# One transfer for the matrix, an early matrix square, zeros in TensorE's waits, and a last state that is never formed

## The diff under test

- adj comes in one transfer of 256 KB, in place of two of 128 KB. x comes in two transfers of two graphs each, in place of four.
- The turned adj is made, copied and split in two halves, each in a PSUM bank of its own; the square (`power0`) is set ahead of the first graph's `turn0:0`.
- `wake` is 7 products on zeros in place of 10; 6 stand ahead of `power0` and 4 ahead of `hop0_a` of graph 0, in the bank that is then overwritten.
- For graph 3 the last state isn't formed: `kept` is turned and -0.25 of it added to x1 early, `lifted` is turned and half of it added later.
- Graph 3's peak and bias of the softmax are made for each tile of nodes alone. `warm` stands near the head of ScalarE's list. The lists of all engines are woven anew.

```diff
-WAKES = 10
+WAKES = 7
+KEEP = {'power0': 6, 'hop0_a': 4}
...
-    stats0:0 adj_lo norm0:0 stats0:1 adj_t_lo h0_lo:0 norm0:1 bias_lo stats0:2 stats0:3 power0_lo h0_lo:1 norm0:2
...
+    adj_t_lo:0.1 stats0:0 adj_lo adj_t_lo:0.0 norm0:0 stats0:1 h0_lo:0 power0_lo norm0:1 stats0:2 bias_lo stats0:3
+    h0_lo:1 norm0:2 norm0:3 x1:0 stats1:0 h0_lo:2 x1:1 h0_lo:3 stats1:1 norm1:0 gate_lo ht_lo:0.0 norm1:1 x1:2
...
+    variance:2 kept:3.4 lift:3.4 shift:2 inv_t0:1 x1_kept:3 values_t0:1 inv_t1:1 x2:3 values_t1:1 stats2:3
...
-    adj_hi adj_t_hi h0_hi:0 h0_turned:0 bias_hi power0_hi power0_copy h0_turned:1 hops0_a h0_hi:1 hops0_b h0_hi:2
...
+    adj_hi adj_t_hi:0.1 adj_t_hi:0.0 h0_hi:0 power0_hi power0_copy h0_turned:0 bias_hi h0_hi:1 h0_turned:1 hops0_a
+    hops0_b hops0:1 h0_turned:2 h0_hi:2 warm gate_hi h0_hi:3 hops0:2 power1_hi h1_hi:0 state0:0 state_hi:0.0
...
-    wake@0 turn_adj@3 turn0:0@0 power0@5 power0_rest hop0_a@3 turn0:1@2 hop0_a_low out0:0@0 power1@6 out0:1@3
...
+    wake@0 turn_adj:0.1@3 turn_adj:0.0@7 power0@2 power0_rest turn0:0@5 hop0_a@3 hop0_a_low power1@5 hop0_b@4
+    turn0:1@6 hop0:1@2 out0:0@1 hop0_low:1 out0_hops:0 turn0:2@4 out0:1@6 out0_hops:1 hop0:2@0 hop0_low:2 turn0:3@1
...
+    w4_low:3.4 column:2@0 w5:3.4@4 w34:3.4 u5:3.4 var:2@1 hop3:0@3 back_kept:3@7 row:2@0 back:3@5 turn3:0@2
...
-    pick var_eps0:0 rstd0:0 var_eps0:1 rstd0:1 cheb0 var_eps0:2 var_eps0:3 rstd0:2 rstd0:3 gate_sums var_eps1:0
...
+    var_eps0:0 rstd0:0 pick var_eps0:1 rstd0:1 cheb0 var_eps0:2 rstd0:2 var_eps0:3 rstd0:3 gate_sums var_eps1:0
...
-                for t in range(NT):
-                    sp.dma_start(adj_nat[:, t, :], adj[:, t * N:(t + 1) * N]).then_inc(adj_landed[t], 16)
-                sp.dma_start(x0[0], x[:, 0]).then_inc(x_landed[0], 16)
-                sp.dma_start(x0[1], x[:, 1]).then_inc(x_landed[1], 16)
+                sp.dma_start(adj_nat.rearrange("p t n -> p (t n)"), adj).then_inc(adj_landed, 16)
+                sp.dma_start(x0_all[:, 0:2, :], x[:, 0:2]).then_inc(x_landed[0], 16)
                 sp.dma_start(theta_raw[:], theta).then_inc(theta_landed, 16)
                 sp.wait_ge(bias_zero, 1)
                 sp.dma_start(bias_rows[0:LOW + 1, :], bias0).then_inc(bias_landed, 16)
-                for g in range(2, GRAPHS):
-                    sp.dma_start(x0[g], x[:, g]).then_inc(x_landed[g], 16)
+                sp.dma_start(x0_all[:, 2:4, :], x[:, 2:4]).then_inc(x_landed[1], 16)
...
-                    dve.wait_ge(adj_t_hi_set, 1)
-                    low_of(adj_tr_lo, bank("turn_adj").rearrange("p (t n) -> p t n", t=NT), adj_tr_hi, adj_t_lo_set)
+                    dve.wait_ge(adj_t_hi_set, at("adj_t_hi", 0, k))
+                    low_of(adj_tr_lo[:, k, :], bank("turn_adj", 0, k)[:, 0:N], adj_tr_hi[:, k, :], adj_t_lo_set)
...
+                def x1_kept(g, k):
+
+                    dve.wait_ge(back_kept_sum, at("back_kept", g))
+                    dve.scalar_tensor_tensor(x1[g], bank("back_kept", g)[:, 0:N], -0.25, x1[g], ALU.mult, ALU.add).then_inc(x1_kept_set, 1)
+
                 def x2_step(g, k):
                     dve.wait_ge(back_sum, at("back", g))
+                    if ("x1_kept", g, 0) in count:
+                        dve.wait_ge(x1_kept_set, at("x1_kept", g))
                     dve.scalar_tensor_tensor(x2[g], bank("back", g)[:, 0:N], 0.5, x1[g], ALU.mult, ALU.add).then_inc(x2_set, 1)
...
+                def peak_half(t):
+                    def step(g, k):
+                        dve.wait_ge(scores_set[t], at(f"scores_t{t}", g))
+                        dve.scalar_tensor_tensor(peak[g][:, t:t + 1], top[g][:, t:t + 1], LEAK, top[g][:, t:t + 1], ALU.mult, ALU.max).then_inc(peak_half_set[t], 1)
+                    return step
+
+                def nbias_half(t):
+                    def step(g, k):
+                        dve.wait_ge(peak_half_set[t], at(f"peak_t{t}", g))
+                        dve.wait_ge(score_rs_set, at("rs", g))
+                        dve.tensor_scalar(nbias[g][:, t:t + 1], peak[g][:, t:t + 1], score_rs[g], -1.0, ALU.mult, ALU.mult).then_inc(nbias_half_set[t], 1)
+                    return step
...
-                    act.wait_ge(adj_t_sum, 1)
-                    act.activation(adj_tr_hi, bank("turn_adj").rearrange("p (t n) -> p t n", t=NT), ACT.Copy).then_inc(adj_t_hi_set, 1)
+                    act.wait_ge(adj_t_sum, at("turn_adj", 0, k))
+                    act.activation(adj_tr_hi[:, k, :], bank("turn_adj", 0, k)[:, 0:N], ACT.Copy).then_inc(adj_t_hi_set, 1)
...
+                def on_zeros(out, times):
+
+                    zeros = nc.const_aps.tensor(0.0, (P, P), F32)
+                    for _ in range(times):
+                        pe.matmul(out[:, 0:P], zeros, zeros, start=True, stop=False, skip_group_check=True)
+
+                def wake(g, k):
+                    on_zeros(bank("wake"), WAKES)
+
                 def turn_adj(g, k):
-                    out = take("turn_adj", 0, 0, adj_t_lo_set, 1)
+                    out = take("turn_adj", 0, k, adj_t_lo_set, at("adj_t_lo", 0, k))
                     pe.wait_ge(ident_set, 1)
                     for t in range(NT):
-                        pe.wait_ge(adj_landed[t], 16)
-                        for r in range(NT):
-                            last = pe.transpose(out[:, r * N + t * P:r * N + (t + 1) * P], adj_nat[:, t, r * P:(r + 1) * P], ident[:])
+                        pe.wait_ge(adj_landed, 16)
+                        last = pe.transpose(tiles(out, t), adj_nat[:, t, k * P:(k + 1) * P], ident[:])
                     last.then_inc(adj_t_sum, 1)
 
                 def power0(g, k):
                     out = take("power0", 0, 0, adj2_set, 1)
+                    on_zeros(out, KEEP["power0"])
                     pe.wait_ge(adj_hi_set, NT)
-                    pe.wait_ge(adj_t_hi_set, 1)
+                    pe.wait_ge(adj_t_hi_set, NT)
                     node_product(out, adj_tr_hi, adj_nat_hi, True)
...
                     out = take("hop0_a", g, k, hops0_a_set, at("hops0_a", g))
+                    on_zeros(out, KEEP["hop0_a"] if g == 0 else 0)
                     pe.wait_ge(adj_lo_set, NT)
...
+                def back_kept(g, k):
+
+                    out = take("back_kept", g, k, x1_kept_set, at("x1_kept", g))
+                    pe.wait_ge(kept_set, at("kept", g, STEPS - 1))
+                    turn(out, kept[g], back_kept_sum)
+
                 def back(g, k):
                     out = take("back", g, k, x2_set, at("x2", g))
-                    state_ready(pe, g, STEPS)
-                    turn(out, state[g], back_sum)
+                    if ("back_kept", g, 0) in count:
+                        pe.wait_ge(lifted_set, at("lift", g, STEPS - 1))
+                        turn(out, lifted[g], back_sum)
+                    else:
+                        state_ready(pe, g, STEPS)
+                        turn(out, state[g], back_sum)
```

More of the change, by code:

```diff
@@ L46 @@
 VECTOR = """
-    stats0:0 adj_lo norm0:0 stats0:1 adj_t_lo h0_lo:0 norm0:1 bias_lo stats0:2 stats0:3 power0_lo h0_lo:1 norm0:2
[L48 to L60, removed]
-    stats3:0 var_eps3:0 shift:1 m_lo:3.4 scores_t0:1 scores_t1:1 rh:3.4 spread:2 peak:1 square:2 nbias:1 h3_lo:0
@@ new lines @@
+    h0_lo:1 norm0:2 norm0:3 x1:0 stats1:0 h0_lo:2 x1:1 h0_lo:3 stats1:1 norm1:0 gate_lo ht_lo:0.0 norm1:1 x1:2
+    stats1:2 m_lo:0.0 power1_lo ht_lo:1.0 rh:0.0 norm1:2 kept:0.0 lift:0.0 state:0.0 ht_lo:2.0 m_lo:1.0 ht_lo:0.1
+    rh:1.0 m_lo:2.0 m_lo:0.1 kept:1.0 lift:1.0 rh:0.1 state:1.0 rh:2.0 kept:0.1 lift:0.1 state:0.1 ht_lo:1.1
+    kept:2.0 lift:2.0 x1:3 ht_lo:0.2 state:2.0 stats1:3 m_lo:1.1 m_lo:0.2 ht_lo:2.1 norm1:3 rh:0.2 rh:1.1 ht_lo:3.0
+    m_lo:2.1 kept:1.1 kept:0.2 lift:0.2 state:0.2 rh:2.1 lift:1.1 m_lo:3.0 state:1.1 ht_lo:0.3 kept:2.1 rh:3.0
@@ new lines @@
+    m_lo:0.3 lift:2.1 ht_lo:1.2 state:2.1 rh:0.3 kept:3.0 m_lo:1.2 kept:0.3 ht_lo:2.2 lift:0.3 state:0.3 lift:3.0
+    rh:1.2 m_lo:2.2 state:3.0 ht_lo:0.4 kept:1.2 rh:2.2 lift:1.2 m_lo:0.4 ht_lo:3.1 state:1.2 kept:2.2 lift:2.2
+    rh:0.4 state:2.2 m_lo:3.1 ht_lo:1.3 kept:0.4 lift:0.4 ht_lo:2.3 state:0.4 rh:3.1 m_lo:1.3 kept:3.1 x2:0 stats2:0
+    m_lo:2.3 var_eps2:0 lift:3.1 rh:1.3 state:3.1 rh:2.3 kept:1.3 lift:1.3 ht_lo:3.2 state:1.3 kept:2.3 lift:2.3
+    m_lo:3.2 state:2.3 ht_lo:1.4 spread:0 square:0 rh:3.2 variance:0 m_lo:1.4 ht_lo:2.4 shift:0 kept:3.2 lift:3.2
@@ new lines @@
+    state:3.2 rh:1.4 scores_t0:0 scores_t1:0 m_lo:2.4 kept:1.4 ht_lo:3.3 lift:1.4 peak:0 state:1.4 rh:2.4 m_lo:3.3
+    x2:1 nbias:0 stats2:1 kept:2.4 var_eps2:1 lift:2.4 state:2.4 inv_t0:0 rh:3.3 values_t0:0 x2:2 inv_t1:0 stats2:2
+    values_t1:0 var_eps2:2 power2_lo kept:3.3 lift:3.3 state:3.3 spread:1 square:1 x3:0 variance:1 ht_lo:3.4
+    stats3:0 var_eps3:0 shift:1 m_lo:3.4 scores_t0:1 scores_t1:1 rh:3.4 spread:2 peak:1 square:2 nbias:1 h3_lo:0
+    variance:2 kept:3.4 lift:3.4 shift:2 inv_t0:1 x1_kept:3 values_t0:1 inv_t1:1 x2:3 values_t1:1 stats2:3
@@ L67 @@
```

(43 more changed lines are left out.)

56 lines of the change are left out of this document (33 added, 23 removed).

## The computation

```python
h = relu(layernorm(x)); x = x + L0(h)   # Chebyshev convolution
h = relu(layernorm(x)); x = x + L1(h)   # gated recurrence, 5 steps
h = relu(layernorm(x)); x = x + L2(h)   # graph attention
h = relu(layernorm(x)); x = x + L3(h)   # three hops over adj

# L0, both matrices are adj (256 x 256)
x1 = einsum('bnf,nw->bwf', X, A); x2 = 2.0 * einsum('bnf,nw->bwf', x1, A) - X
out = relu(stack([X, x1, x2, x1, x2]) @ Theta1 + bias)

# one step of L1, m_in and m_out are adj @ h
u3 = h @ u3_w.T + u3_b
z = sigmoid(av @ w3_w.T + w3_b + u3); r = sigmoid(av @ w4_w.T + w4_b + u3)
hv = tanh(av @ w5_w.T + w5_b + (r * h @ u5_w.T + u5_b))
h = (1.0 - z) * h + z * hv
```

## Where the time went without the edit

| what | value |
|---|---|
| time, median of 3 runs | 117.08 us (117.02 to 117.2) |
| time of the profiled execution | 116.51 us |
| its span, slowest of 8 cores | 114.7 us (core 3) |
| spans of all cores | 112.1 to 114.7 us |
| TensorE, VectorE, ScalarE, GpSimd busy | 94%, 77%, 68%, 41% |
| TensorE's share of the chain that ended last | 80% |
| new state of one graph on VectorE, mean | 575 ns |
| mean granted clock, core 2 (span 112.1 us) | 1.000 |
| mean granted clock, core 3 (span 114.7 us) | 0.985 |

### One profiled run, no edit

One profiled execution on the slowest core, in us unless ns is written; L12 is line 12 of the kernel. 1 busy time (PEld: TensorE's weight loads), 2 busy tenths in 40 slices (PEclk: granted clock), 3 DMA queues, 4 the chain that ended last, 5 costly groups with the idle time before them and its releaser, 6 DMA issues.

```text
span 114.7 us, 2511 instructions; the slowest of 8 cores (112.1 to 114.7 us)
## 1 busy us (share of the span) xinstructions
...
## 2 busy tenths in 40 slices
...
## 3 DMA queue, kind: packets, MB, share of 16 engines
...
...
## 4 chain that ended last, share of the span: by engine, by line
PE 80%; issue 8%; POOL 4%; DVE 4%; ACT 2%; POOLq 0%; DVEq 0%
PE psum L775 15%; PE psum L788 9%; PE psum L793 8%; PE psum L798 8%; PE psum L961 8%; PE psum L794 7%; PE psum L782 7%; PE psum L768 7%; PE psum L808 3%; PE psum L1005 2%; PE psum L981 2%; POOL rstd L358 1%; DVE y L449 1%; PE psum L989 1%; PE psum L978 1%
## 5 line engine op out<-in xcount | busy, mean ns | idle before, releaser
L373 POOL TENSOR_TENSOR state_lo<-state,state_hi 128x256 fp32r<-128x256 f32 x20 | 15.3, 763 | 29.7 <-ACT state_hi L661 29.7
L793 PE MATMUL psum<-m_hi,gate_hi 128*128 128x256 f32 x60 | 18.6, 310 | 0.0
L358 POOL TENSOR_TENSOR rstd<-var_eps,minus_half 128x2 f32<-128x2 f32 x16 | 11.8, 737 | 13.5 <-DVE var_eps L442 13.0
L798 PE MATMUL psum<-m_lo,gate_hi 128*128 128x256 f32 x60 | 17.0, 287 | 0.0
L794 PE MATMUL psum<-m_hi,gate_lo 128*128 128x256 f32 x60 | 16.8, 280 | 0.0
L434 DVE BATCH_NORM_STATS2 moments_of<-x 128x6 f32<-128x256 f32 x16 | 6.8, 432 | 7.1 <-DMA x<-x 6.8
L674 ACT ACTIVATE r_gate<-psum,gate_b 128x256 f32<-128x256 f32 x20 | 9.4, 475 | 4.3 <-PE psum L798 4.0
L961 PE MATMUL psum<-rh,gate_u 128*128 128x256 f32 x40 | 12.0, 382 | 0.2 <-DVE rh L483 0.2
L501 DVE SCALAR_TENSOR_TENSOR state<-kept,lifted 128x256 f32<-128x256 f32 x20 | 11.5, 575 | 0.3
L775 PE MATMUL psum<-both_tr_hi,ht_hi 128*128 128x256 f32 x40 | 11.6, 313 | 0.0
L798 PEld LDWEIGHTS psum<-m_lo,gate_hi 128*128 128x128 f32 x60 | 11.3, 189 | 0.4 <-DVE m_lo L399 0.4
...
## 6 DMA issues: line engine op xcount, KB each, us to landing
...
```

The lines of the kernel that those rows point to most:

```text
L358: pool.tensor_tensor(rstd[layer][g], var_eps[layer][g], minus_half[:], ALU.pow).then_inc(rstd_set[layer], 1)
L373: pool.tensor_tensor(state_lo[g], state[g], state_hi[g].bitcast(F32), ALU.subtract).then_inc(state_lo_set, 1)
L793: pe.matmul(out, gate_hi[:, which, :], v_hi, start=start, stop=False, skip_group_check=True)
L798: return pe.matmul(out, gate_hi[:, which, :], v_lo, start=False, stop=False, skip_group_check=True)
```

## Forecast, written ahead of the run

TensorE was taken to bind from 9.28 us on, after waiting for x. Head gains of at most 3.8 us and 0.1 us at the tail, less 0.5, 0.2 and 1.3 us, gave about -1.9 us: 115.2 us, between 113.8 and 116.9 us.

## Timing with the edit

Change in run time: -1.1%.

| what | before | after |
|---|---|---|
| time, median of 4 runs | 117.13 us | 115.92 us |
| ratio, with 95% interval | | 0.9891 (0.9846 to 0.9935) |
| profiled execution: time | 116.51 us | 115.9 us |
| its span, slowest core | 114.7 us (core 3) | 114.1 us (core 5) |
| first use of x, mean of the cores, latest | 5.41, 6.84 us | 6.06, 7.07 us |

The account below looks back on a forecast made before the run.

Parts of the forecast that it names:

- What binds and what the wait holds: Head: TensorE binds from 9.28 us on; before, it idles 3.06 us for the first normalized graph, then squares adj at lowered clock.
- Moving the square of adj into the wait frees 2.57 us: Head, TensorE: the square's twelve products go into the wait for x, freeing their 2.57 us behind 9.28 us.
- A held clock brings 0.7 us more for other products: TensorE up to 14 us: if zeros hold the clock, products other than the square save some 0.7 us more.
- The clock stays up: Head, TensorE: the condition that products on zeros in the waits hold the granted clock, before at 0.55 and 0.78.
- x lands 0.5 us earlier: Head, transfers: fewer issues ahead of x land graph 0 some 0.5 us sooner.
- Zeros ahead of the first hop cost 0.5 us: Head, TensorE: the 4 products on zeros ahead of the first hop cost about 0.5 us beyond the wait they fill.
- The last state of graph 3 left out gives 0.1 us at the tail: Tail: the missing state saves 0.575 us on graph 3's chain, counted as 0.1 us because TensorE is busy with other graphs.
- turning its part `kept` costs 0.2 us: Graph 3's last state, TensorE: turning kept is counted as a cost of 0.2 us.
- 1.3 us taken off for new waits on VectorE and GpSimd: Before the recurrence: VectorE, busy 2.59 of 2.8 us, can't follow TensorE's gain fully; 1.3 us off for new waits there and on GpSimd.
- The strongest way to a slower time: Head: clock stays low, 20 added zero passes delay the first hop, new order adds waits; 117.9 us; slower has chance 0.11.
- the main term: Head, TensorE: the square of adj put into the wait for x, freeing 2.57 us.

## Review

### Why the prediction was right in its direction and too high in its size

The forecast was 115.2 us (113.8 to 116.9), from a sum of -1.9 us; measured were 115.92 us, 1.2 us less in the medians; the ratio of 0.9891 makes it 1.3 us (0.8 to 1.8).

The main cause of the gain is that the square of adj is done in TensorE's wait for the first normalized graph, at full clock. With the square put back behind the first graph's turn, five cores still held the clock, and they took 1.0 us longer from the first use of x to the end (107.93 to 108.09 us against 107.06 in the mean); three cores whose clock fell took 1.6 to 2.1 us longer. That is the largest loss of any part undone alone. It holds within the new order of the engines' lists: no run moves the square alone in the old ones.

The clock is the smaller part. With products on zeros added to the kernel before and the clock held, seven cores took 107.73 us in the mean, against 108.24 us for the kernel before and 107.06 us for the changed one. So about 0.5 us of the length is clock and waits for the second graph's x, and 0.7 us is left for the square, the last state and the new order together. In time, the four of ten executions of that kernel whose slowest core held the clock took 116.65 us in the mean, against 116.83 for the kernel before in the same comparison; the changed kernel has 115.92.

Step by step:

- **What binds and what the wait holds: right.** The forecast read 3.06 us of idle TensorE, waiting for the first normalized graph, and a square of adj at low clock behind it. After the change the square's 12 products are out of the chain and the granted clock is 1.00 from 9.2 to 14 us.
- **Moving the square of adj into the wait frees 2.57 us: mis-sized.** That was its length at the low clock, so a part of the clock's price was already in it. At full clock it is 1.44 us, and with the clock held its early place is worth 1.0 us, for its copies (1.07 us on ScalarE, 1.12 us on VectorE) then stand bare ahead of graph 0's second hop. The two thirds of the square that need the low parts of adj still wait for x, since VectorE takes the statistics of x first.
- **A held clock brings 0.7 us more for other products: right in kind, too large, and on the wrong ground.** The forecast took it from a clock of 0.78 over 2 us, which comes to 0.44 us. With zeros added alone to the kernel before the ratio is 1.001 (0.9969 to 1.005), since in six of ten executions the slowest core still read 0.985; the four that held took 0.2 us less than the kernel before (116.65 against 116.83 us). On the core with the latest x 0.90 us won at the first hop was 0.12 us at x1. In the changed kernel the added zeros are worth 0.5 us in the medians (116.46 without them) and 0.8% by the ratios (0.9973 against 0.9891): without them four of eight cores came to the square at half clock (1.19 us for four products in place of 0.71) and ended 0.36 to 0.65 us later, counted from the first use of x. A core that lost the clock only behind the square, with 0.50 from 9 to 12 us, ended no later (107.09 us). So the clock counts where the square is.
- **The clock stays up: right, and it takes zeros and early square together.** In the changed kernel, with its own transfers, with those of before and with the last state formed, no core read below 0.997 in the seventeen executions behind the ratios. Without the zeros one to four cores read below 0.99 in each of ten; with the zeros and a late square the slowest core did in five of six.
- **x lands 0.5 us earlier: wrong.** With the transfers of before the changed kernel has a ratio of 0.9897 and its latest first use of x at 7.06 us, against 0.9891 and 7.07 us. Issuing fewer transfers ahead of x did not bring it in earlier on the core that counts.
- **Zeros ahead of the first hop cost 0.5 us: wrong.** They run from 9.90 to 10.95 us beside ScalarE's copies of the square, which bind. Without them the four cores that reached full clock before the square took 106.98 to 107.19 us from the first use of x, as with them (106.98 to 107.18 us).
- **The last state of graph 3 left out gives 0.1 us at the tail, and turning its part `kept` costs 0.2 us: mis-sized.** Forming and turning the last state again cost 0.40 us in the mean of the cores, with the turn of `kept` taken out in the same step. The forecast argued from TensorE being busy for 3.79 of 4 us late in the kernel. But busy at 94 to 98 us says nothing of the place at 89 us where the state is turned: with the state formed, TensorE stood there for 0.57 us.
- **1.3 us taken off for new waits on VectorE and GpSimd: not shown, and too much.** The parts as measured come to some 1.8 us (1.0 for the square, 0.4 for the state, and about 0.4 for the clock, between the 0.2 us of time and the 0.5 us of length), and the length fell by 1.2 us, so about 0.6 us is left for what the new order costs. That is an estimate, as the parts hang together: undone one by one they cost 0.26, 1.27 and 0.40 us, 1.9 us in sum, and undone together 2.5 us. With the square late, the added zeros left out and the last state formed, the rest of the change costs 1.3 us against the kernel before (109.55 against 108.24 us), part of it through a lower clock (0.971 to 0.985 in the mean); that this is the 1.3 us of the forecast is chance.

The forecast counted gains of 3.9 us and costs of 2.0 us where the runs give some 1.8 and 0.6 us. Both were too high, and they offset each other. That the forecast came within 0.7 us is in part luck.

The strongest way to a slower time, a clock that stays low so that the zeros only delay, didn't come: the mean clock is 0.998 to 1.000 on all cores of the profiled execution. The chance of 0.83 for faster had its ground in the main term, a wait that the trace showed; the size was off because that term was taken at its slow length, and those for the transfers, the tail and the new waits were guesses.

On the clock, the Trainium skill says ("TensorE: Matmul & The Clock Gate", section "What's actually happening") that the gate which follows TensorE's activity passes either half of the pulses or all of them, 1.2 or 2.4 GHz. The traces agree: in windows of 1 us the kernel before reads 0.50 on its core 5 from 9 to 11 us and 1.00 from 12 us, and 0.55 and 0.78 are mixes over a change. The same page warns (section "Seeing it yourself") that the gate's trace events have been seen to be unreliable. Here the entries that exist agree with the pace of the products; what fails is that entries are missing. Without the added zeros core 1 has none before 13.39 us, the table prints 1.00 from 5 to 9 us, and its products run at half pace.
